# Reordering ScalarE's evictions and TensorE's projection in the attention chunks of an eight-core kernel

## The chip, the cores and the metric

The kernel runs on all 8 cores of one Trainium2 chip, four images of a batch of 32 on each core. The metric is the device time of the slowest core, in microseconds (us).

## The reference

Two residual layers on an image batch `x` of shape 32 x 128 x 48 x 48. The first is a dynamic convolution (a generated 3 x 3 kernel per image) on the group-normalised image. The second, where the change is, is Nystrom attention with 8 heads of 16 channels, n = 2304 tokens and m = 64 landmarks:

```python
q, k, v = split(seq @ w_qkv);  q = q * d ** -0.5
q_land, k_land = means of q and k over n / m tokens
attn1 = softmax(q @ k_land.T)          # n x m
attn2 = softmax(q_land @ k_land.T)     # m x m
attn3 = softmax(q_land @ k.T)          # m x n
out = attn1 @ pinv(attn2) @ (attn3 @ v) + conv33(v)
x = x + (out @ w_out + b_out)
```

`pinv` is an iterated pseudo-inverse whose scale needs the whole batch, so every core works it out before its own attention.

## The kernel before

After the convolution phase and the pseudo-inverse phase comes `phase_attention`, in which each core goes through its four images one after the other. Each image has two stages. In the first (`scores3`, `token_max`, `values3`) tokens are taken 256 at a time. In the second, which the change edits, the 2304 tokens are taken in `NCH` = 6 chunks of `CW` = 384 tokens. For images 0 to 2 these chunks also prepare the next image: its k, v and q projections, and the running maxima of its landmark scores. For the last image there is no next one, and the simpler `last_chunks` runs on TensorE and VectorE. ScalarE uses one `chunks(b, follows)` for both, with `follows` false for the last image.

Every engine has its program written out by hand, in order, and the engines meet at semaphores only. An engine does not pass an instruction that waits. In one chunk `c` with `follows`, the work is:

- **TensorE** (PE), in this order: `scores1` (L1677 and L1680, the four head pairs into PSUM banks 0 to 3); `project` k (L1739); `project` v (L1737); `turn_residual(c - 1)` (L1721, into bank 0; in chunk 0 `turn_wt`, L1688, instead); `landmark_max` 0 (L1751); `project` q (L1739); `project_out(c - 1)` (L1729, into bank 1); `landmark_max` 1 (L1751); in chunk 0 `pinv_values` (L1698); `landmark_max` 2 and 3 (L1755, into banks 2 and 3); `values1` (L1709 numerators, L1711 denominators).
- **ScalarE** (ACT): `exp1` of pairs 0 and 1 (L1488); eviction of k, in fp32 and again in bf16 (L1513, L1514); `exp1` of pairs 2 and 3 (L1488); eviction of v (L1510); in chunk 0 the copy of `wbd` (L1544); eviction of q (L1513, L1514); `projection_out(c - 1)` (L1531); in chunk 0 the copy of `W2` (L1551).
- **VectorE** (DVE): `add_residual(c - 1)` (L1419); the maxima of `landmark_max` 0 and 1 (L1393) and of 2 and 3 (L1396); `normalise(c)`: the reciprocal of the denominators (L1411), then the multiplication (L1413).
- **GpSimd** (POOL): two copies of v's halo (L1199, L1201) after v's eviction, and the addition of the projected chunk to the image (L1325).

The projections and `landmark_max` 0 and 1 share two auxiliary PSUM banks, taken in turn along the list `nxt`:

```python
nxt += [("k", c), ("v", c), ("m3", c * PAIRS), ("q", c), ("m3", c * PAIRS + 1)]
```

A use takes the other bank than the use before it, and waits until the use two places back was read (`aux_bank`). So k, `landmark_max` 0 and `landmark_max` 1 of one chunk go through one bank, v and q through the other. q waits for the eviction of v, and `landmark_max` 1 for VectorE's reduction of `landmark_max` 0.

Other waits near the change: `landmark_max` 2 waits for both exponentials of the chunk, as does `values1`; `values1` of a later chunk also waits for `normalise` of the chunk before (`nd_free`); `project_out(c - 1)` waits for `add_residual(c - 1)` (`y_ready`) and for ScalarE to have taken the projection before (`wo_taken`); `turn_wt` waits for the first exponential of chunk 0 and for VectorE's `wt`; `pinv_values` waits for `wbd`, and `values1` of chunk 0 for `W2`.

Of the kernel before, what the change touches and what calls it, by code (L numbers as in the profile page):

```python
# [1204 lines left out]
def phase_attention(nc, g):  # L1205
# [14 lines left out]
    with ExitStack() as ph:  # L1220
# [62 lines left out]
        def rt_banks(follows):  # L1283

            return (0, 1) if follows else (6, 7)
# [7 lines left out]
        @block.sync  # L1293
        def _(sp):
            def store(b):

                for first, stop in ((0, NCH),) if b + 1 < MINE else ((0, NCH - 2), (NCH - 2, NCH)):
                    sp.wait_ge(fin, b * NCH + stop)
                    cols = slice(CW * first, CW * stop)
                    sp.dma_start(out[b][:, cols], X1[:, b, cols]).then_inc(out_stored, 16)  # L1300

            for b in range(MINE):
                store(b)
            sp.wait_ge(out_stored, 16 * (MINE + 1))
# [159 lines left out]
        @block.scalar  # L1464
        def _(act):
            a = nc.scalar

            def norm(n, c):

                cols = slice(CW * c, CW * (c + 1))  # L1470
                a.activation(XN[:, cols], X1[:, n, cols], ACT.Identity, bias=NM2[:, n:n + 1], scale=R2[:, n:n + 1]).then_inc(xn_ready, 1)

            def exp3(b, u):

                act.wait_ge(sim_ready, b * ISSUED + (u + 1))
                if u >= 2:
                    act.wait_ge(av_tiles, b * NB + (u - 1))
                    act.wait_ge(summed, b * NB + (u - 1))
                slot = 2 * (u % 2)
                a.activation(E3[:, slot:slot + 2, :].rearrange("p t (j c) -> p j t c", j=PAIRS),  # L1480
                             PS[:, 0:PAIRS, 0:2 * S3].rearrange("p j (t c) -> p j t c", t=2), ACT.Exp).then_inc(sim_done, 1)

            def exp1(b, c, g):

                act.wait_ge(sim_ready, b * ISSUED + (NB + c + 1))
                if g == 0 and not (b == 0 and c < 2):
                    act.wait_ge(nd_ready, b * NCH + (c - 1))
                a.activation(E1[:, c % 2, 2 * g:2 * g + 2, :], PS[:, 2 * g:2 * g + 2, 0:CW], ACT.Exp).then_inc(sim_done, 1)  # L1488

            def residual(b, h):  # L1490

                bank, before = aux(b, ("res", h))
                act.wait_ge(aux_ready[bank], before + 1)
                if h == 0:
                    act.wait_ge(res_turned, b * NCH + NCH)
                a.copy(RES[:, :, DH * h:DH * (h + 1)], PS[:, AUX[bank], 0:NT * DH].rearrange("p (t d) -> p t d", d=DH)).then_inc(aux_free[bank], 1)

            def token_shift(b, c):

                bank, before = aux(b, ("m1t", c))  # L1500
                act.wait_ge(aux_ready[bank], before + 1)
                a.copy(tok_shift[:, CW * c:CW * (c + 1)], PS[0:M1_N, AUX[bank], 0:CW]).then_inc(aux_free[bank], 1)

            def project(b, what, c):

                bank, before = aux(b, (what, c))
                act.wait_ge(aux_ready[bank], before + 1)
                ps, cols = PS[:, AUX[bank], 0:CW], slice(CW * c, CW * (c + 1))
                if what == "v":
                    a.copy(VP[:, TPC * c:TPC * (c + 1), :], ps.rearrange("p (t d) -> p t d", t=TPC)).then_inc(aux_free[bank], 1)  # L1510
                    return
                dst, low, scale = (qT, qTb, QSCALE) if what == "q" else (kT, kTb, 1.0)
                a.mul(dst[:, cols], ps, scale)  # L1513
                a.mul(low[:, cols], ps, scale).then_inc(aux_free[bank], 1)  # L1514

            def landmark_shift(b):

                for j in range(2):
                    bank, before = aux(b, ("m3t", j))
                    act.wait_ge(aux_ready[bank], before + 1)  # L1520
                    for p in range(2):
                        row = ROWS * (2 * j + p)
                        last = a.copy(land_shift[row:row + 1, :], PS[0:1, AUX[bank], 128 * p:128 * (p + 1)])
                    last.then_inc(aux_free[bank], 1)

            def projection_out(b, c):

                act.wait_ge(wo_ready, b * NCH + (c + 1))
                if not (b == 0 and c < 2):
                    act.wait_ge(fin, b * NCH + (c - 1))  # L1530
                a.activation(Z[:, c % 2, :], PS[:, rt_banks(True)[1], 0:CW], ACT.Identity, bias=bo).then_inc(wo_taken, 1)  # L1531

            def chunks(b, follows):

                for c in range(NCH):
                    exp1(b, c, 0)
                    if follows:
                        project(b, "k", c)
                    exp1(b, c, 1)
                    if follows:  # L1540
                        project(b, "v", c)
                    if c == 0:
                        act.wait_ge(wt_turned, b + 1)
                        a.copy(wbd[:], PS[:, 0, 0:128]).then_inc(wbd_ready, 1)  # L1544
                    if follows:
                        project(b, "q", c)
                    if follows and c >= 1:
                        projection_out(b, c - 1)
                    if c == 0:
                        act.wait_ge(w2_ps, b + 1)  # L1550
                        a.copy(W2[:], PS[:, 1, 0:128]).then_inc(w2_ready, 1)  # L1551
                if follows:
                    for h in range(NH // 2):
                        residual(b, h)
                    projection_out(b, NCH - 1)
                    act.wait_ge(qbd_ready, b + 1)
                    landmark_shift(b)
                    for h in range(NH // 2, NH):
                        residual(b, h)

            for p in range(PAIRS):
                last = a.copy(IAb[ROWS * p:ROWS * p + 2, :, :], K[0:2, K_IA:K_IA + 2 * LM].rearrange("p (h m) -> p h m", h=2))
            last.then_inc(ia_ready, 1)

            def image(b, follows):

                for u in range(NB):
                    exp3(b, u)
                    if 1 <= u < 1 + NCH and follows:
                        norm(b + 1, u - 1)  # L1570
                    for c in turns_due(u):
                        token_shift(b, c)
                token_shift(b, NCH - 1)
                chunks(b, follows)

            images(act, image)

        @block.tensor
        def _(pe):
# [144 lines left out]
            def project_out(b, c, follows):  # L1724

                pe.wait_ge(y_ready, b * NCH + (c + 1))
                if c >= 1:
                    pe.wait_ge(wo_taken if follows else fin, b * NCH + c)
                mm(PS[:, rt_banks(follows)[1], 0:CW], wo, Y[:, c % 2, :], start=True, stop=True).then_inc(wo_ready, 1)  # L1729
# [36 lines left out]
            def chunks(b):  # L1766

                for c in range(NCH):
                    scores1(b, c, True)
                    if c == 0:  # L1770
                        token_shift(b, NCH - 1)
                        sums3(b)
                    pe.wait_ge(xn_ready, b * NCH + (c + 1))
                    project(b, "k", c)
                    project(b, "v", c)
                    if c == 0:
                        turn_wt(b)
                    else:
                        turn_residual(b, c - 1, True)
                    landmark_max(b, c, 0)  # L1780
                    project(b, "q", c)
                    if c >= 1:
                        project_out(b, c - 1, True)
                    landmark_max(b, c, 1)
                    if c == 0:
                        pinv_values(b)
                    landmark_max(b, c, 2)
                    landmark_max(b, c, 3)
                    values1(b, c)
                for h in range(2):  # L1790
                    residual(b, h)
                turn_residual(b, NCH - 1, True)
                for h in range(2, NH // 2):
                    residual(b, h)
                project_out(b, NCH - 1, True)
                landmark_shift(b)
                for h in range(NH // 2, NH):
                    residual(b, h)
# [114 lines left out]
```

## Time and profile before

| what | value |
| --- | --- |
| time, median of 3 runs | 762.54 us (761.67 to 764.02) |
| the profiled execution's own time | 762.62 us |
| its span on the slowest core (core 2) | 760.8 us |
| spans of the eight cores | 753.4 to 760.8 us |
| TensorE busy in the span | 644.0 us (85%) |
| VectorE busy | 554.3 us (73%) |
| ScalarE busy | 531.4 us (70%) |
| GpSimd busy | 399.9 us (53%) |

The span runs from the first to the last instruction of the slowest core; the profiled execution's time is 1.8 us longer than it. Busy shares are averages over phases that have different limits, so they don't say what a change in one stage is worth. Matmuls are pipelined: the record of one overlaps that of the next, so times are best read from start to start. An fp32 projection over 384 columns shows as two matmul records.

### The profile page before, as it was taken

How to read it: one execution, taken by the hardware profiler on the slowest of the kernel's cores; microseconds unless marked ns; L12 is line 12 of the kernel's file. 1: busy time of each engine (PE TensorE's matmuls, PEld its weight loads, DVE VectorE, ACT ScalarE, POOL GpSimd, SP SyncE). 2: the span in 40 equal slices, each digit the busy share in tenths (PEclk: the TensorE clock that was granted, in tenths of full speed). 3: DMA queues.
4: the chain of work that ended last, by engine and by line, in shares of the span. 5: the costliest groups of instructions: out<-in, count | busy, mean ns of one | idle time of the engine just before them, and what ended most of it. 6: DMA issues, size and time to landing. Idle time of an engine off the chain costs nothing. (4 is left out here: it accounts for less than half of the span.)

```text
span 760.8 us, 17888 instructions; the slowest of 8 cores (753.4 to 760.8 us)
## 1 busy us (share of the span) xinstructions
PE 644.0 (85%) x6782; PEld 369.6 (49%) x6806; DVE 554.3 (73%) x1145; ACT 531.4 (70%) x1189; POOL 399.9 (53%) x372
## 2 busy tenths in 40 slices
PE   1999888888998888886779888989898889988885
PEld 0444444444444444444348885544554455445531
DVE  2698888888888898866638995577457745774466
ACT  3599999999999999976447995655565557554530
POOL 2388889888888888864504532523252325222400
PEclk9999999999999999998999998999999999999988
DMA  8342333352333333000000000000100010001001
GB/s 253 125 141 110 126 125 126 106 178 101 116 122 126 126 125 125 3 1 1 0 1 1 1 1 2 3 1 1 64 2 1 1 64 2 1 1 64 3 1 63
DMA packets 7941, 45.94 MB, mean 60 GB/s; under 512 B 688, under 2 KB 2736, under 8 KB 3376
## 3 DMA queue, kind: packets, MB, share of 16 engines
q1 hardware_dynamic: 7856, 44.79, 16.9%
q8 instruction: 55, 0.90, 0.5%
q14 instruction: 30, 0.25, 0.1%
HBM read 40.07 MB, written 4.72 MB: 59 GB/s over the span
## 5 line engine op out<-in xcount | busy, mean ns | idle before, releaser
L717 PE MATMUL PS<-c_FP,c_Wd 128*64 128x288 f32 x768 | 108.3, 417 | 0.7 <-ACT c_FP L544 0.7
L349 DVE SCALAR_TENSOR_TENSOR X<-PS,c_bias_o,X 128x576 f32<-128x576 f32 x128 | 98.3, 803 | 2.0 <-PE PS L686 2.0
L368 DVE TENSOR_REDUCE c_raw<-X 128x3 f32<-128x768 f32 x96 | 86.9, 930 | 0.3 <-issue 0.2
L1383 DVE TENSOR_REDUCE M<-PS 128x8 bf16<-128x512 f32 x72 | 46.4, 687 | 55.3 <-remote 35.3
L254 POOL TENSOR_TENSOR c_hx<-X 128x1152 f32<-128x1152 f32 x32 | 84.2, 2631 | 3.8 <-DVE c_wcs L381 3.5
L704 PE MATMUL PS<-X,c_wcs 128*32 128x384 f32 (+1 forms) x768 | 78.4, 498 | 1.0 <-ACT c_FP L544 0.2
L1488 ACT ACTIVATE E<-PS 128x768 f32<-128x768 f32 x48 | 38.4, 813 | 52.8 <-PE PS L1680 52.8
L261 POOL TENSOR_TENSOR c_sum<-X 128x1152 f32<-128x1152 f32 x31 | 71.0, 2292 | 4.9 <-issue 4.6
L1411 DVE RECIPROCAL rec<-PS 128x384 f32<-128x384 f32 x24 | 61.4, 2558 | 16.8 <-PE PS L1711 16.8
L518 ACT ACTIVATE junk<-X 128x2304 bf16<-128x2304 f32 x32 | 68.8, 2149 | 2.7 <-DMA X<-in_x 2.0
L717 PEld LDWEIGHTS PS<-c_FP,c_Wd 128*64 128x64 f32 x768 | 52.1, 137 | 35.4 <-ACT c_FP L544 3.4
L529 ACT ACTIVATE junk<-X 128x2304 bf16<-128x2304 f32 x32 | 67.7, 2115 | 0.0
L544 ACT ACTIVATE c_FP<-PS,c_fb 128x384 f32<-128x384 f32 x96 | 54.0, 603 | 17.0 <-PE PS L704 16.9
L267 POOL TENSOR_TENSOR c_sum<-c_sum 128x576 f32<-128x576 f32 x31 | 40.6, 1309 | 34.5 <-DVE c_wcs L381 34.2
L1362 POOL TENSOR_TENSOR E<-E 128x512 f32<-128x512 f32 x32 | 40.6, 1270 | 33.2 <-ACT E L1480 33.2
L686 PE MATMUL PS<-c_Y,c_T 32*128 32x288 f32 x512 | 55.4, 447 | 1.3 <-DVE X L349 1.3
L570 ACT ACTIVATE c_ex<-PS,c_nmx 128x64 f32<-128x64 f32 x128 | 38.5, 313 | 21.2 <-DVE c_nmx L412 21.2
L1199 POOL COPY VH<-X 32x384 f32<-32x384 f32 (+1 forms) x24 | 11.5, 477 | 77.1 <-ACT X L1510 76.1
L1480 ACT ACTIVATE E<-PS 128x1024 f32<-128x1024 f32 x36 | 36.9, 1025 | 18.3 <-PE PS L1604 18.3
L980 POOL TENSOR_SCALAR V<-Q 128x512 f32<-128x512 f32 x24 | 20.1, 839 | 42.5 <-DVE Q L1041 22.6
L1739 PE MATMUL PS<-X,W 128*128 128x384 f32 x72 | 32.9, 538 | 11.3 <-ACT X L1510 11.3
L1393 DVE TENSOR_REDUCE pm<-PS 128x1 f32<-128x384 f32 x36 | 19.9, 554 | 26.6 <-PE PS L1751 26.6
(204 smaller groups left out, 1570.6 us busy)
## 6 DMA issues: line engine op xcount, KB each, us to landing
X<-in_x SPq DMA_DIRECT2D x32, 1152.0 KB, 5.2
out<-X SPq DMA_DIRECT2D x3, 1152.0 KB, 4.3
out<-X SPq DMA_DIRECT2D x1, 768.0 KB, 3.2
c_T<-in_tables SPq DMA_DIRECT2D x1, 609.5 KB, 10.6
TM<-in_skew SPq DMA_DIRECT2D x1, 512.0 KB, 8.0
TNP<-in_skew SPq DMA_DIRECT2D x1, 384.0 KB, 9.7
out<-X SPq DMA_DIRECT2D x1, 384.0 KB, 2.3
K<-in_consts SPq DMA_DIRECT2D x1, 377.0 KB, 8.6
```

The lines of the kernel that those rows point to most:

```text
L254: p.tensor_tensor(hx[:], X[:, u % XRING, 0:N // 2], X[:, u % XRING, N // 2:N], ALU.add).then_inc(x_half, 1)
L261: p.tensor_tensor(sum1[:], seg[:, :, 0:SEG // 2], seg[:, :, SEG // 2:SEG], ALU.add)
L349: v.scalar_tensor_tensor(out_rows(X1[:, b % MINE, :], half, par), PS[:, O_BANK + par:O_BANK + par + 3:2, 0:YCOLS].rearrange("p h (i w) -> ...
L368: v.tensor_reduce(raw2[:, n % 2, KK * k:KK * (k + 1)], part, axis=AX.XY, op=ALU.max)
L518: a.activation(junk[:, int(u == 1)], src, ACT.Square, scale=N ** -0.5, accum_out=st[:, u % 2, 2:3])
L529: a.activation(junk[:, 1], src, ACT.Square, scale=N ** -0.5, accum_out=st[:, b % 2, 3:4]).then_inc(x1_squared, 1)
L544: a.activation(FP[:, per * c:per * (c + 1), 1:WW + 1], PS[:, f_bank(c), F_COLS[c]].rearrange("p (i w) -> p i w", w=WW), ACT.Relu, bias=fb[ ...
L686: last = mm(PS[:, O_BANK + q, 0:YCOLS], wfz[rows, q, :], Y[rows, b % 2, YCOLS * half:YCOLS * (half + 1)], start=True, stop=True)
L704: last = mm(dst[:, WW * (first - per * c):WW * (last_ - per * c)], wcs[:, m % 2, :], rows[:, r0:r0 + 2 * (last_ - first) - 1:2, :], start= ...
L717: last = mm(PS[64 * h:64 * (h + 1), Y_BANK + half, Y_COLS], Wd[:, m % 2, 64 * dx:64 * (dx + 1)], FP[:, i0:i0 + 2 * per - 1:2, dx:dx + WW], ...
L1383: v.tensor_reduce(bass.AP(groups.tensor, groups.offset, [list(groups.ap[0]), [ROWS, PAIRS], [1, 2]]), PS[:, AUX[bank], :].rearrange("p (g ...
L1411: v.reciprocal(rec[:], PS[:, DEN_BANK, 0:CW])
```

## The change

On ScalarE the eviction of v, and in chunk 0 the copy of `wbd`, go ahead of the second exponential. On TensorE `landmark_max` 2 and 3 follow directly on 0 and 1, and `project_out(c - 1)` comes after all four; in chunk 0 `pinv_values` comes after them too. The order in which the auxiliary banks are taken, and the programs of VectorE and GpSimd, stay as they are.

```diff
                     exp1(b, c, 0)
                     if follows:
                         project(b, "k", c)
-                    exp1(b, c, 1)
-                    if follows:
                         project(b, "v", c)
                     if c == 0:
                         act.wait_ge(wt_turned, b + 1)
                         a.copy(wbd[:], PS[:, 0, 0:128]).then_inc(wbd_ready, 1)
+                    exp1(b, c, 1)
                     if follows:
                         project(b, "q", c)
...
                     landmark_max(b, c, 0)
                     project(b, "q", c)
-                    if c >= 1:
-                        project_out(b, c - 1, True)
                     landmark_max(b, c, 1)
+                    landmark_max(b, c, 2)
+                    landmark_max(b, c, 3)
                     if c == 0:
                         pinv_values(b)
-                    landmark_max(b, c, 2)
-                    landmark_max(b, c, 3)
+                    else:
+                        project_out(b, c - 1, True)
                     values1(b, c)
```

## Rows read from the trace of the kernel before

**Rows 1.** Windows: stage of image 0's chunks; busy us and count by engine, granted clock, DMA.
```profile
485.67:531.43 45.76, 40.73 (x306) 20.43 (x306) 31.91 (x42) 24.84 (x50) 13.80 (x23) 1.00 0.01 1
```
**Rows 2.** The chain that ended last, in image 0's chunk 3: start, length, what.
```profile
509.93 0.86 PE PS L1739 x2
...
511.68 0.70 ACT E L1488
512.38 0.38 ACT X L1510
...
512.80 0.91 PE PS L1739 x2
513.72 0.65 PE PS L1729 x2
514.36 0.16 PE PS L1751
514.52 0.33 PE PS L1755 x2
514.85 0.78 PE PS L1709 x8
515.63 0.65 PE PS L1711 x8
```
**Rows 3.** Timeline of VectorE, TensorE and GpSimd in the same chunk.
```profile
508.77 2.56 DVE L1411 RECIPROCAL rec<-PS 128x384 f32<-128x384 f32 x1 [0.30 <-PE PS L1711]
510.61 0.83 PE L1737 MATMUL PS<-W,X 128*128 128x128 f32 x6
512.05 0.56 DVE L1419 TENSOR_TENSOR Y<-PS,Y 128x384 f32<-128x384 f32 x1
512.52 0.55 DVE L1393 TENSOR_REDUCE pm<-PS 128x1 f32<-128x384 f32 x1
512.99 0.49 POOL L1199 COPY VH<-X 32x384 f32<-32x384 f32 x1 [4.29 <-ACT X L1510]
514.20 0.33 PE L1751 MATMUL PS<-junk,QBDb 128*128 128x384 bf16 x1
514.78 0.85 PE L1709 MATMUL PS<-E,W 128*32 128x384 f32 x8
516.34 2.56 DVE L1411 RECIPROCAL rec<-PS 128x384 f32<-128x384 f32 x1 [0.29 <-PE PS L1711]
```
**Rows 4.** Timeline: VectorE in image 0's chunks 0 and 1, the two reciprocals.
```profile
493.82 2.56 DVE L1411 RECIPROCAL rec<-PS 128x384 f32<-128x384 f32 x1 [0.61 <-PE PS L1711]
...
501.19 2.56 DVE L1411 RECIPROCAL rec<-PS 128x384 f32<-128x384 f32 x1 [0.30 <-PE PS L1711]
```
**Rows 5.** Timeline of the last image: a matmul that waits for VectorE.
```profile
734.43 0.56 DVE L1413 TENSOR_TENSOR Y<-PS,rec 128x384 f32<-128x384 f32 x1
...
735.14 0.85 PE L1709 MATMUL PS<-E,W 128*32 128x384 f32 x8 [0.41 <-DVE Y L1413]
```
**Rows 6.** Timeline of image 1's chunk 0.
```profile
566.02 0.82 ACT L1488 ACTIVATE E<-PS 128x768 f32<-128x768 f32 x1
566.29 0.30 PE L1688 MATMUL PS<-K,wt 128*128 128x128 f32 x1 [0.40 <-DVE wt L1406]
...
567.07 0.31 ACT L1544 COPY wbd<-PS 128x128 f32<-128x128 f32 x1
567.26 0.91 PE L1739 MATMUL PS<-X,W 128*128 128x384 f32 x2 [0.50 <-ACT X L1510]
...
568.01 0.33 PE L1751 MATMUL PS<-junk,QBDb 128*128 128x384 bf16 x1
...
568.26 0.66 PE L1698 MATMUL PS<-wbd,ZT 64*64 64x32 f32 x16
...
568.97 0.27 ACT L1551 COPY W<-PS 128x128 f32<-128x128 f32 x1
```
**Rows 7.** Timeline of the last image's chunk 0: ScalarE's idle time before `W2`.
```profile
721.80 0.27 ACT L1551 COPY W<-PS 128x128 f32<-128x128 f32 x1 [0.83 <-PE PS L1698]
```
**Rows 8.** One line of VectorE in the pseudo-inverse: duration ns min/median/max.
```profile
L1034 DVE SCALAR_TENSOR_TENSOR V<-CQ,V x24: 678/1092/1124, 406.0 to 455.9; 128x512 f32<-128x512 f32 x24
```

## The prediction

> **What bounds the kernel now.** I went from the page to the busy time by stage, then to the chain that ended last, then to the timeline of one chunk. By stage, a chunk stage of an image that has a next one takes 45.76 us with TensorE busy in 40.73 of it at granted clock 1.00, which is the 2.4 GHz level [rows 1]; three of the four images have such a stage (one row stands for them), and the edit can gain something only there. TensorE isn't short of work, but it isn't full either, so the chain has to say what holds it.
>
> The chain through chunk 3 of image 0 [rows 2] passes from TensorE (projection of k) to ScalarE (k's two evictions, the second exponential for 0.70, v's eviction for 0.38), back to TensorE for q (0.91), and stays there: output projection 0.65, maxima 0.16 and 0.33, numerators and denominators 0.78 and 0.65, next scores. So q waits for v's eviction, because the two share an auxiliary bank, and v's eviction stands behind an exponential that q doesn't need. VectorE's reciprocal starts 7.57 us after the one before [rows 3]; that is the period, and it repeats in chunks 2 to 5 of each of the three images. From chunk 0's reciprocal to chunk 1's it is 7.37 [rows 4].
>
> **The change part by part.** Nothing is added or removed: the same instructions, waits and transfers, in another order. No DMA is issued by the moved steps, and SP's queue isn't passed.
>
> *ScalarE, chunks 1 to 5.* v's matmuls end at 510.61 + 0.83 = 511.44 [rows 3], before ScalarE comes free of k at 511.68 in the chain's terms [rows 2], so v's eviction can take the exponential's place at once, from 511.68 to 512.06. q then starts at 512.10 where it started at 512.80: 0.70 earlier. The exponential now runs beside q; who waits for it is `landmark_max` 2 and `values1`, both behind q in TensorE's order. It ends at 512.06 + 0.70 = 512.76 and q at 512.10 + 0.91 = 513.01, so its cover is q itself; without that cover its 0.70 would come back whole.
>
> *What is late next.* `landmark_max` 1 is now the first instruction behind q, and it writes the bank that VectorE must first clear by reducing `landmark_max` 0. Before, the output projection stood between them. VectorE reduces only after `normalise` and `add_residual` of the chunk before: from the reciprocal's start at 508.77 to the end of that reduction at 512.52 + 0.55 = 513.07 is 4.30 us [rows 3], and nothing in the edit makes it shorter. Without a wait `landmark_max` 1 would end at 513.01 + 0.16 = 513.17. With it, its start is 513.07 plus a hand-over. For the hand-over I take 735.14 - (734.43 + 0.56) = 0.15 from a matmul that does wait for VectorE [rows 5]: it starts at 513.22 and ends 0.33 later at 513.55, so 0.38 of the 0.70 is lost again. Everything behind it on TensorE stands with it: two maxima, the output projection, the numerators, the next scores. So the new period is a loop through VectorE and TensorE:
>
> - reciprocal to the end of the reduction: 4.30
> - hand-over: 0.15
> - from the start of `landmark_max` 1 to that of what follows the three maxima: 0.58, as from 514.20 to 514.78 now [rows 3]
> - the output projection: 0.91 as a projection takes when its weights could not be loaded ahead (q after its wait, from its start to its end), against 0.65 when they could [rows 2]
> - numerators and denominators: 0.65 + 0.65; the first falls from 0.78 because its waits are now met under a projection of 0.65 and not under a maximum of 0.16
> - to the next reciprocal: 0.06, as from 515.63 + 0.65 = 516.28 to 516.34 [rows 2, 3]
>
> Sum 7.30 us. I take 0.91 with the gap because k, the other fp32 projection that follows bf16 matmuls, takes 0.86 where 0.65 is the price of a hidden one [rows 2]; 0.58 and 0.91 together put 0.18 on the path, k's row 0.21. The low end has those weights loaded under the maxima: the projection ends at 513.22 + 0.33 + 0.33 + 0.65 = 514.53, and the period is 7.12. The high end keeps 0.78 for the numerators as well: 7.43.
>
> The Trainium skill ("TensorE: Matmul & The Clock Gate", Part 2, step-by-step) says that weight loads are pulled ahead of matmuls in flight while the matmuls themselves stay in program order. By its first half the sum would be 7.12; by its second half the held `landmark_max` 1 holds all behind it. The row of k at 0.86 disagrees with a free pull-ahead in this program, so the row decides.
>
> The output projection itself comes later in the chunk. Its result is taken by ScalarE, which by then has only q's evictions ahead of it, and the next scores wait for that taking with 1.3 us of numerators and denominators as cover, for one activation over as many columns as v's eviction (0.38 in the chain). Its operand, `add_residual`, ends at 512.61 [rows 3], long before. The maxima 2 and 3 reach VectorE about a microsecond earlier than before, which only widens their margin to the next scores. These edits cost nothing.
>
> Chunks 2 to 5 gain 7.57 - 7.30 = 0.27 each, chunk 1 gains 7.37 - 7.30 = 0.07.
>
> *Chunk 0.* Here the second exponential goes behind v's eviction and behind `wbd`, which waits for `turn_wt`. By rows 6 that matmul ends at 566.29 + 0.30 = 566.59; `wbd` would run from about 566.62, the exponential from 566.81 (0.31 less the 0.12 by which activations overlap, 0.82 against 0.70 [rows 2, 6]) to 567.63, where it ended at 566.84: 0.79 late. Queued behind it are q's evictions, `W2`, and on TensorE `landmark_max` 2. That one starts at about 567.75 (a hand-over of 0.12, an estimate a little under that of rows 5), the next 0.16 later, `pinv_values` 0.25 after that (as 568.01 to 568.26 now) at 568.16, to end at 568.82; `W2` follows at 568.87 against 568.97. That is a gain of 0.10: q starts 0.51 earlier (566.75, behind `turn_wt` and a maximum of 0.16, against 567.26), the exponential's lateness takes most of it back, and the maxima no longer cover `W2`, but they no longer stand behind `pinv_values` either. Bounds: -0.2 if `W2`'s 0.27 is exposed without return, +0.5 if q's lead survives whole. In this chunk each 0.1 us by which VectorE's `wt` is late would be late for the exponential too.
>
> *Last image.* `wbd` goes ahead of the second exponential, which needs 0.82 at most; ScalarE sits idle for 0.83 between `wbd` and `W2` [rows 7]. Nothing, at worst 0.1.
>
> Sum: 3 x (4 x 0.27 + 0.07 + 0.10) = 3 x 1.25 = 3.75 us. Against the profiled execution's own 762.62 (0.08 above the median of the runs shown) that is 758.9 us.
>
> **The rivals.**
>
> 1. *The whole wait goes.* If VectorE's reduction comes in time for `landmark_max` 1, each of chunks 1 to 5 gains 0.70: 3 x (5 x 0.70 + 0.10) = 10.8, 751.8 us. For it: the chain names only ScalarE. Against it: 4.30 us of VectorE work starting at 508.77.
> 2. *The loop at its short end*, 7.12: 3 x (4 x 0.45 + 0.25 + 0.10) = 6.5, 756.2 us. It is what the pull-ahead of weights would give.
> 3. *The change does little.* Each hand-over in the new order is paid in full, the loop is 7.43: 3 x (4 x 0.14 - 0.06 + 0.10) = 1.8, 760.8 us; with chunk 0 at its lower bound 761.7. TensorE's wait for v's eviction has then turned into one for the reduction.
> 4. *Slower: GpSimd beside VectorE.* v's eviction ends 0.70 earlier, so the first halo copy moves from 512.99 to 512.29 and falls on `add_residual` (512.05 to 512.61) and the reduction, which now set the period. Before it fell behind both. L1034, which runs beside a GpSimd operation in the pseudo-inverse, takes 1.09 us in the middle and 0.68 at its shortest [rows 8]: a stretch of 0.41. One such stretch in the loop makes it 7.71: chunks 2 to 5 lose 0.14 each, chunk 1 0.34, in all 3 x (0.56 + 0.34 - 0.10) = 2.4, 765.0 us. It decides from 0.25 per chunk on. Against it: L1034 has both inputs in SBUF; `add_residual` has one there and one in PSUM, the reduction only PSUM.
>
> The Trainium skill ("SBUF — State Buffer", Who interferes with whom) says that VectorE contends with GpSimd only with two SBUF inputs or in a two-port mode. By that rule rival 4's price is zero; L1034 agrees with its first half, and no row here shows `add_residual` beside a GpSimd copy.
>
> **How the numbers follow.** My forecast has 0.42, rival 1 0.08, rival 2 0.23, rival 3 0.17, rival 4 0.10. The likeliest gives 758.9 us, by itself 757.3 to 760.3 (the loop between 7.21 and 7.37, chunk 0 near its value). The range from 755.0 to 762.3 takes in rivals 2 and 3 with chunk 0's bounds and leaves out rivals 1 and 4: 0.82. About 0.3%, 2.3 us, is what a measurement of this kernel can tell from no change: below 760.25 is faster. Nearly all of the forecast's 0.42 and rivals 1 and 2 lie there: 0.71. Rival 3 and the forecast's edge are within it: 0.20. Rival 4, mostly beyond 764.8, and mishaps like it: 0.09.
>
> **What would show it.** Right: q starts straight behind `landmark_max` 0; in chunks 1 to 5 the chain runs from the reciprocal through L1413, L1419 and L1393 into L1751, and TensorE's wait before the second L1751 is put down to VectorE; reciprocals are 7.1 to 7.45 us apart in chunks 2 to 5, and the chunk stage falls from 45.76 to about 44.5. The weights' term is right if the output projection takes about 0.9 from its load to its end. Wrong: reciprocals 6.9 apart with ScalarE and q in the chain (rival 1); L1419 or L1393 longer than 0.56 (rival 4); `W2` of chunk 0 more than 2.7 us behind `turn_wt`, where it is now (566.29 to 568.97); or a granted clock under 1.00 in the stage, which nothing in these rows announces.

## The result, and the profile after

The changed kernel took 756.96 us in the median of 4 runs (755.29 to 757.93), against 762.11 for the kernel before (4 runs, 760.86 to 764.02). The ratio is 0.9927 with a 95% interval of 0.9902 to 0.9952: 5.6 us faster, between 3.7 and 7.5. The forecast was 758.9, in a range of 755.0 to 762.3. Ratios, here and below, leave out executions in which the cores of one die ran at a lower clock and took longer; medians don't.

The slowest core is not the same one in both profiles (core 2 before, core 0 after), and the cores come out of the earlier phases up to 8.5 us apart, so I compare a stretch that doesn't depend on this: from VectorE's first reciprocal in image 0's chunk stage (L1401) to the same instruction of the last image. It holds the three chunk stages that the change edits and is nearly the same on every core: 231.11 to 231.23 us before, 225.03 to 225.11 after. The stretch is 6.07 us shorter. I call it *the stretch* below. What follows it, the last image's chunks to the end, took 42.2 to 45.2 us before and 42.6 to 45.6 after, by core.

In code and profile after, TensorE's lines stand one number lower than before (L1739 is L1738, and so on).

Image 0's chunk stage by windows (the columns of [rows 1]) takes 43.82 where it took 45.76, with TensorE about as busy as before (41.06 us against 40.73), still at granted clock 1.00:

```profile
486.15:529.97 43.82, 41.06 (x307) 19.63 (x306) 31.81 (x42) 25.55 (x50) 13.39 (x22) 1.00 0.01 1
```

The chain that ended last, through chunk 3 of image 0, answers to [rows 2]:

```profile
508.54 2.56 DVE rec L1411
...
511.18 0.56 DVE Y L1413
...
511.83 0.56 DVE Y L1419
512.38 0.47 DVE pm L1393
512.86 0.05 issue
512.91 0.34 PE PS L1750
513.24 0.33 PE PS L1754 x2
513.57 0.65 PE PS L1728 x2
514.21 0.78 PE PS L1708 x8
515.00 0.69 PE PS L1710 x8
...
515.71 2.56 DVE rec L1411
```

ScalarE and the projections of k and q have left the chain. It is a loop now: VectorE's reciprocal, product, residual and the reduction of maximum 0, then TensorE's maximum 1 (L1750) and all that is queued behind it. Reciprocals stand 7.17 us apart where they stood 7.57 apart [rows 3]; from chunk 0 to chunk 1 they stand 7.17 apart where it was 7.37 [rows 4]. The timeline of the same chunk shows the steps one by one:

```profile
511.13 0.49 ACT L1510 COPY X<-PS 128x384 f32<-128x384 f32 x1
511.49 0.84 ACT L1488 ACTIVATE E<-PS 128x768 f32<-128x768 f32 x1
511.68 0.91 PE L1738 MATMUL PS<-X,W 128*128 128x384 f32 x2
511.83 0.56 DVE L1419 TENSOR_TENSOR Y<-PS,Y 128x384 f32<-128x384 f32 x1
511.86 0.49 POOL L1199 COPY VH<-X 32x384 f32<-32x384 f32 x1 [3.01 <-ACT X L1510]
512.30 0.55 DVE L1393 TENSOR_REDUCE pm<-PS 128x1 f32<-128x384 f32 x1
512.91 0.34 PE L1750 MATMUL PS<-junk,QBDb 128*128 128x384 bf16 x1 [0.32 <-DVE pm L1393]
513.24 0.35 PEld L1728 LDWEIGHTS PS<-Y,W 128*128 128x128 f32 x2
513.40 0.81 PE L1728 MATMUL PS<-Y,W 128*128 128x384 f32 x2
```

v's eviction (L1510) runs ahead of the exponential (L1488). q (L1738) starts at once behind it, 2.25 us after k's start at 509.43 where it was 2.94 (509.86 to 512.80), and maximum 1 then stands 0.32 us for VectorE's reduction. GpSimd's halo copy now runs beside the addition (L1419), which still takes 0.56. The output projection's weights (L1728, PEld) are loaded at 513.24, while the maxima run.

### The profile page after: what moved, and what is told of

It is laid out like the page before. It is cut to its first block and busy times, and to the rows that moved or that the text cites. A ratio compares the mean times of both kernels' runs of the same rounds, so it can differ in the third digit from the quotient of the medians.

```text
span 756.1 us, 17912 instructions; the slowest of 8 cores (749.6 to 756.1 us)
## 1 busy us (share of the span) xinstructions
PE 651.0 (86%) x6806; PEld 370.0 (49%) x6806; DVE 554.7 (73%) x1145; ACT 532.7 (70%) x1189; POOL 398.8 (53%) x372
## 5 line engine op out<-in xcount | busy, mean ns | idle before, releaser
L717 PE MATMUL PS<-c_FP,c_Wd 128*64 128x288 f32 x768 | 106.5, 411 | 0.7 <-ACT c_FP L544 0.7
L1488 ACT ACTIVATE E<-PS 128x768 f32<-128x768 f32 x48 | 38.9, 821 | 46.7 <-PE PS L1679 46.7
L1325 POOL TENSOR_TENSOR X<-X,Z 128x384 f32<-128x384 f32 x18 | 17.9, 997 | 46.9 <-ACT Z L1531 46.9
L523 ACT ACTIVATE c_junkm<-c_hx 128x1152 bf16<-128x1152 f32 x32 | 38.6, 1207 | 0.6 <-POOL c_hx L254 0.6
```

The lines of the kernel that those rows point to most:

```text
L717: last = mm(PS[64 * h:64 * (h + 1), Y_BANK + half, Y_COLS], Wd[:, m % 2, 64 * dx:64 * (dx + 1)], FP[:, i0:i0 + 2 * per - 1:2, dx:dx + WW], ...
```

## The experiments

Each ratio is to the kernel before as it was timed beside that run. Its median was 764.56 us beside both halves, VectorE's swap and the doubled reduction in the full change; 763.50 beside the other two doubled reductions and the first run with the maxima early; 765.40 beside the last two runs. Line numbers of one instruction differ by up to two from kernel to kernel.

**ScalarE's half alone.** TensorE keeps the order of before.

```diff
 exp1(b, c, 0)
 project(b, "k", c)
-exp1(b, c, 1)
 project(b, "v", c)
 # chunk 0: wait for wt_turned, copy wbd
+exp1(b, c, 1)
 project(b, "q", c)
```

> ScalarE's half alone: the eviction of v (and wbd) ahead of the second exponential, TensorE in the order of before, with the output projection between q and maximum 1. Theory L (after the change, a chunk is a loop through VectorE: reciprocal, Y, residual, reduction of maximum 0, and only then maximum 1): the output projection fills the time until that reduction is done, nothing waits for it, and each of chunks 1 to 5 keeps nearly the whole 0.70: reciprocals about 6.9 us apart, some 750 to 753 us, faster than the full change. Rival T (TensorE's new order carries a good part of the gain): no better than the full change, 757 us or more, reciprocals at 7.2 or above.

Measured: 750.55 us, ratio 0.9823 (0.9782 to 0.9864), 13.5 us faster than before and so more than the full change. The stretch is 219.23 to 219.56 us on the eight cores, 11.9 shorter than before. Timeline of VectorE, maximum 1 and the scores' weight load in image 1's chunk 2:

```profile
572.22 2.56 DVE L1411 RECIPROCAL rec<-PS 128x384 f32<-128x384 f32 x1 [0.30 <-PE PS L1710]
575.97 0.55 DVE L1393 TENSOR_REDUCE pm<-PS 128x1 f32<-128x384 f32 x1
576.94 0.33 PE L1750 MATMUL PS<-junk,QBDb 128*128 128x384 bf16 x1
577.78 1.01 DVE L1396 TENSOR_REDUCE pm<-PS 128x1 f32<-128x384 f32 x2
579.09 2.56 DVE L1411 RECIPROCAL rec<-PS 128x384 f32<-128x384 f32 x1 [0.30 <-PE PS L1710]
579.12 0.34 PEld L1676 LDWEIGHTS PS<-X,KBD 32*128 32x128 f32 x8 [0.80 <-issue]
```

The reduction of maximum 0 ends at 576.52 and maximum 1 starts at 576.94, with no wait: the output projection fills the time. Reciprocals are 6.87 apart, so the whole 0.70 is kept. Theory L holds and rival T falls: the order on TensorE, added to ScalarE's, makes the kernel slower.

**TensorE's half alone.** ScalarE keeps the order of before.

```diff
 project(b, "q", c)
-project_out(b, c - 1)      # chunks 1 to 5
-landmark_max 1
-pinv_values(b)             # chunk 0
-landmark_max 2, 3
+landmark_max 1, 2, 3
+pinv_values(b) in chunk 0, else project_out(b, c - 1)
 values1(b, c)
```

> TensorE's half alone: all four maxima ahead of the output projection, ScalarE in the order of before. Theory L: q still waits for v's eviction behind the exponential, the same matmuls stand behind q in another order, reciprocals stay 7.5 to 7.65 us apart, 761 to 763 us. Rival T: a good part of the gain is here, 760 us or less.

Measured: 760.46 us, ratio 0.9952 (0.9931 to 0.9974). The stretch is 229.62, 1.5 shorter than before. That lies between what I wrote for theory L (no change, 761 to 763) and for rival T (760 or less). The reciprocals are 7.37 apart in chunks 2 to 5, not 7.57, and the timeline shows why:

```profile
574.25 1.01 DVE L1396 TENSOR_REDUCE pm<-PS 128x1 f32<-128x384 f32 x2
575.31 0.83 PE L1711 MATMUL PS<-E,K 128*32 128x384 f32 x8
576.07 0.31 PEld L1677 LDWEIGHTS PS<-X,KBD 32*128 32x128 f32 x8 [0.62 <-issue]
576.20 2.56 DVE L1411 RECIPROCAL rec<-PS 128x384 f32<-128x384 f32 x1 [0.94 <-PE PS L1711]
583.58 2.56 DVE L1411 RECIPROCAL rec<-PS 128x384 f32<-128x384 f32 x1 [0.94 <-PE PS L1711]
```

The reduction of maximum 3 ends at 575.26. The scores' weights are loaded at 576.07, 0.07 before the denominators (L1711) end at 576.14. With ScalarE's half alone they are loaded only at 579.12, after the denominators' end at 579.02 and 0.33 behind the end of the reduction of maximum 3 at 578.79. In the kernel before, the same gap lay ahead of the scores in the chain. The profile puts it down to "issue". That it is a wait for that reduction (`pair_free`) was at this point only argued; the run with the maxima early, below, tests it. The scores wait for ScalarE's taking of the projection too (`wo_taken`), but that isn't the gap: with TensorE's half alone it ends closer to the reciprocal, 0.87 ahead of it (575.33 to 576.20) where it was 1.25 before (515.09 to 516.34), and the gap is gone. In chunk 0 this half costs 0.31: from L1401 to the first reciprocal 6.72 us against 6.41, because `W2`'s eviction isn't covered by the maxima any more: TensorE stands 0.36 for it. 3 x (4 x 0.20 - 0.31) is the 1.5.

**VectorE's reduction ahead of the addition**, on top of the full change.

```diff
+landmark_max(b, c, (0,))
 add_residual(b, c - 1)     # chunks 1 to 5
-landmark_max(b, c, (0, 1))
+landmark_max(b, c, (1,))
 landmark_max(b, c, (2, 3))
```

> The full change, and on VectorE the reduction of maximum 0 goes ahead of the residual's addition. Theory L: the loop loses the addition (0.56, less some waiting for maximum 0), maximum 1 no longer waits, reciprocals fall from 7.165 to about 6.85 to 6.95 us, some 752 to 754 us. Rival P (the 7.165 is what TensorE's order costs by itself, VectorE's reduction only happens to end there): no change, 756 to 758 us, reciprocals at 7.1 to 7.2.

Measured: 755.92 us, ratio 0.989 (0.9854 to 0.9927); the period is as written, the time is above the 752 to 754 that I wrote. By the times this run is not told apart from the full change (0.9902 to 0.9952). By the stretch it is: 220.8, 4.3 shorter. The profiled execution took 752.02; why others took up to 757.4 is not known. Timeline, image 1's chunk 2:

```profile
574.13 2.56 DVE L1411 RECIPROCAL rec<-PS 128x384 f32<-128x384 f32 x1 [1.07 <-PE PS L1711]
577.34 0.56 DVE L1393 TENSOR_REDUCE pm<-PS 128x1 f32<-128x384 f32 x1
577.99 0.56 DVE L1419 TENSOR_TENSOR Y<-PS,Y 128x384 f32<-128x384 f32 x1
578.01 0.33 PE L1751 MATMUL PS<-junk,QBDb 128*128 128x384 bf16 x1
578.60 0.91 PE L1729 MATMUL PS<-Y,W 128*128 128x384 f32 x2
581.01 2.56 DVE L1411 RECIPROCAL rec<-PS 128x384 f32<-128x384 f32 x1 [1.07 <-PE PS L1711]
```

Maximum 1 follows q without a wait and the period is 6.88. So the 7.17 of the full change is VectorE's order, not what TensorE's order costs by itself: rival P falls. The addition now ends at 578.55, the output projection starts at 578.60, and it takes 0.91, the price I had given it: here its operand really is late.

**The reduction of maximum 0 done twice**, in the full change, in the kernel before and in ScalarE's half alone. The extra result goes to a scratch column.

```diff
 if p == 0:
+    tensor_reduce(rden[:, 0, 0:1], PS[...])   # the same input
     tensor_reduce(pm3[:, p, c:c + 1], PS[...])
```

> The full change with the reduction of maximum 0 done twice on VectorE (the first result goes to a scratch column). Theory L: the reduction is on the loop, so 0.48 per chunk comes back in chunks 1 to 5 and somewhat less in chunk 0: reciprocals at 7.6 to 7.7 us, 763 to 765 us. Rival P: VectorE has a second of slack in each chunk, no change, 756 to 758 us.

> The kernel before with the reduction of maximum 0 done twice. Theory L: in the order of before the output projection stands between q and maximum 1, 1.1 us lie between the reduction's end and maximum 1, so 0.48 more are free: reciprocals 7.55 to 7.6, 761 to 764 us. Rival P (VectorE's share of the chunk is what counts): +0.48 per chunk, 768 us or more.

> ScalarE's half alone with the reduction of maximum 0 done twice. Theory L: the output projection still covers most of the longer reduction, which ends at about 4.78 behind the reciprocal where maximum 1 starts at 4.72: reciprocals rise from 6.87 by at most 0.2 to 7.05, 751 to 754 us, against 0.46 in the full change. Rival P: +0.48 per chunk as in the full change, 757 us or more.

Measured in the full change: 764.57 us, ratio to the kernel before 1.0016 (0.9993 to 1.0039). The stretch is 233.17, 8.1 longer than with the full change; the whole gain is gone. Reciprocals, image 1:

```profile
577.07 2.56 DVE L1413 RECIPROCAL rec<-PS 128x384 f32<-128x384 f32 x1 [0.94 <-PE PS L1712]
580.82 0.55 DVE L1394 TENSOR_REDUCE rden<-PS 128x1 f32<-128x384 f32 x1
584.69 2.56 DVE L1413 RECIPROCAL rec<-PS 128x384 f32<-128x384 f32 x1 [0.94 <-PE PS L1712]
```

They are 7.62 apart: 0.46 more, all of the added instruction. In the kernel before the same instruction costs nothing: 764.54 us, ratio 1.001 (0.9983 to 1.0037), the stretch 231.2 to 231.4, reciprocals 7.57 apart (578.08 to 585.65). With ScalarE's half alone it was 754.3 us, ratio 0.9879 (0.9862 to 0.9895), just above what I wrote. There the reciprocals of chunks 2 to 5 are 6.98 apart, 0.11 more; chunk 1 pays 0.19 (6.99 against 6.80), and chunk 0, which has no output projection to cover it, 0.46 (6.27 against 5.81). 3 x (4 x 0.11 + 0.19 + 0.46) = 3.3 is what the stretch grew by. VectorE's busy share in the chunk says nothing about this: the same 0.47 us is free, nearly free or paid in full, by what TensorE issues between q and maximum 1.

**Maxima 2 and 3 early.** ScalarE's half, and in chunks 1 to 5:

```diff
 project(b, "q", c)
-project_out(b, c - 1)
-landmark_max 1
 landmark_max 2, 3
+project_out(b, c - 1)
+landmark_max 1
 # VectorE reduces 0, 2, 3, 1 in place of 0, 1, 2, 3
```

> ScalarE's half of the change, and in chunks 1 to 5 TensorE issues maxima 2 and 3 behind q, then the output projection, then maximum 1; VectorE reduces 0, 2, 3, 1. Theory G (the gap ahead of the next scores, put down to issue, is a wait for the reduction of maximum 3, whose release the load of the scores' weights follows by 0.33 us): the reduction comes early enough, the gap of 0.13 and the slower first scores (0.93 against 0.86) go, reciprocals 6.65 to 6.7 us apart against 6.87 with ScalarE's half alone, 747 to 749 us, the fastest. Rival N (the gap is what so many waits cost on TensorE whatever their state): 6.85 to 6.9, 750 to 752 us. Rival W (maxima 2 and 3 now come so early that they wait for the second exponential): over 6.9.

Measured: 750.57 us, ratio 0.9828 (0.9808 to 0.9847). Timeline, image 1's chunk 2:

```profile
573.18 2.56 DVE L1411 RECIPROCAL rec<-PS 128x384 f32<-128x384 f32 x1 [0.90 <-PE PS L1712]
577.43 1.02 DVE L1396 TENSOR_REDUCE pm<-PS 128x1 f32<-128x384 f32 x2
579.71 0.31 PEld L1678 LDWEIGHTS PS<-X,KBD 32*128 32x128 f32 x8 [0.62 <-issue]
579.85 2.56 DVE L1411 RECIPROCAL rec<-PS 128x384 f32<-128x384 f32 x1 [0.90 <-PE PS L1712]
```

The reduction of maximum 3 ends at 578.45, more than a microsecond ahead, and the period is 6.67: 0.20 less than with ScalarE's half alone, as theory G had it. The same waits in the same number cost nothing when they are met early, so rival N falls, and so does rival W, who had over 6.9. The stretch is 216.42 to 216.50, 2.8 shorter. But the time is that of ScalarE's half alone and not the 747 to 749 of theory G. The two kernels were run again side by side:

> The kernel with maxima 2 and 3 early, side by side with ScalarE's half alone on one chip. From the first reciprocal of image 0 to that of the last image its three chunk stages took 216.4 us on every core against 219.3, but the slowest core's time was the same (750.57 and 750.55), with the last image at a lower granted clock on four of eight cores. Theory H (the clock of the last image came out so by chance): 747 to 749 us, 2 to 3 less than ScalarE's half alone. Rival S (the shorter stage itself brings the lower clock): equal to it within 1 us again, the tail of the slowest core 44 us or more.

> ScalarE's half alone again, beside the kernel with maxima 2 and 3 early. Theory H: 750 to 751 us, 2 to 3 us more than its neighbour, its stage at 219.3 and its tail at 42.5 to 43.1. Rival S: equal to its neighbour within 1 us.

Measured: 751.83 us, ratio 0.9813 (0.9772 to 0.9853), with the maxima early, and 752.8, ratio 0.983 (0.9792 to 0.9867), with ScalarE's half alone. These don't tell the two apart. The stretches came out again as before (216.4 to 216.6 and 219.2 to 219.5). What follows the stretch did not agree so well: with the maxima early, three cores of eight took 44.8 to 45.2 us at a granted clock of 0.79 (the mean of the stretch shown; 1.00 is 2.4 GHz) in this profile (in the first, four took 43.6 to 45.2 at 0.79 or 0.80); with ScalarE's half alone seven of eight took 42.4 to 43.1 and one 44.1. Two cores of the second profile with the maxima early (cores 1 and 4), from the last image's L1401 to the end:

```profile
702.77:747.60 44.83, 28.81 (x203) 11.82 (x203) 26.82 (x27) 9.61 (x15) 0.00 (x0) 0.79 0.07 27
```

```profile
699.46:741.60 42.14, 26.80 (x203) 10.71 (x203) 26.82 (x27) 9.61 (x15) 0.00 (x0) 0.84 0.07 29
```

The instructions are the same in number, and VectorE and ScalarE are as busy; TensorE's records are longer at the lower clock. The gain of 2.8 is made in the chunk stages. The slowest core, by which the time goes, gave it back outside them, and not only in the last image: in the two pairs of profiles the slowest core of the kernel with the maxima early reached the stretch 2.0 and 1.1 us later than its neighbour's (488.49 against 486.46, 489.53 against 488.41), and took 0.9 and 1.2 longer after it (43.58 against 42.68, 43.64 against 42.46). Both kernels run the same program up to the chunk stage, which begins under 2 us ahead of the stretch.

Theory H's 747 to 749 did not come, and the two kernels are within 1 us as rival S said, though the slowest core's last image took 43.6 and not 44 or more. What rival S gives as the cause, the shorter stage, isn't needed for the lower clock: with the reduction doubled in the kernel before, whose stretch is among the longest, six of eight cores took 43.9 to 45.6 us at 0.79 or 0.80, against eight of sixteen in the two profiles with the maxima early and none of sixteen in those of ScalarE's half alone. What brings the lower clock stays open.

## Why the prediction was right, and where not

- **v's eviction takes the exponential's place, q starts 0.70 earlier: right.** In chunks 1 to 5 the exponential runs beside q and nobody waits for it. Alone, this edit gives 0.70 in each of chunks 2 to 5.
- **Maximum 1 then waits for VectorE, and the chunk is a loop through both: right.** The chain shows it in place of ScalarE; taking the addition out of the loop gave 0.29 per chunk back, adding a reduction cost 0.46.
- **The size of the loop: off, 7.30 against 7.17.** From the reciprocal to the reduction's end 4.32 (forecast 4.30). The hand-over took 0.05, not 0.15. From maximum 1's start to the output projection's end it took 514.21 - 512.91 = 1.30, not 1.49: the projection's weights were loaded while the maxima ran, and it paid 0.65. Numerators and denominators took 0.78 + 0.69, not 1.30; the numerators kept the price that I had let fall. Errors of -0.10, -0.19 and +0.17, with +0.02 and -0.04 for the rest, add up to -0.14: that the sum came this close is in part luck, as errors of 0.29 one way met 0.17 the other. In 15 chunks the 0.13 make 2.0 of the 2.3 us by which the gain was more than forecast.
- **The row of k was the wrong one to price the output projection by.** The output projection cost the path the 0.65 of rival 2 and not my 0.91, and the loop is nearer to rival 2's 7.12, which had the hand-over and the numerators wrong as I had. My sign for it, 0.9 from the load to the end, came out (513.24 to 514.21) and shows nothing, as the load ran beside the maxima. The Trainium skill's "TensorE: Matmul & The Clock Gate" (Part 2, step-by-step), which has weight loads pulled ahead of matmuls in flight, was borne out by the load at 513.24. k itself still takes 0.85 from the end of its scores to its own end in this kernel (509.49 to 510.34); what holds its load back was not tried.
- **"These edits cost nothing", of the maxima 2 and 3: a step that failed in its reason.** I took the earlier maxima to widen a margin that was there. There was none: in the kernel before, the next scores waited for the reduction of maximum 3, and TensorE's half alone won 0.20 in each of chunks 2 to 5 by ending that wait. The chain of the kernel before has it as a gap under the name "issue", and I passed over it; below it stand the timeline's lines of the reduction and the load:

```profile
515.63 0.65 PE PS L1711 x8
516.28 0.14 issue
516.41 0.93 PE PS L1677 x8
```

```profile
515.04 1.01 DVE L1396 TENSOR_REDUCE pm<-PS 128x1 f32<-128x384 f32 x2
516.38 0.34 PEld L1677 LDWEIGHTS PS<-X,KBD 32*128 32x128 f32 x8 [0.80 <-issue]
```

This miss moved nothing in my sum: the new loop doesn't pass through the scores, and maximum 1 stands 0.32 for VectorE, more than the 0.20. It did hide what each half is worth. The halves give 0.70 and 0.20; together they give only 0.41, because the moved output projection uncovers maximum 1.

- **Chunk 0: right in kind.** From L1401 to the first reciprocal 6.41 before, 6.23 after in images 1 and 2 (6.31 in image 0): a gain of 0.18 for a forecast 0.10. It is ScalarE's gain of 0.60 (5.81 in its half alone) less what TensorE's order costs there.
- **Last image: not told.** Its eight times spread over 3 us in either kernel, with medians of 42.9 before and 43.0 after; this can't test a worst case of 0.1.
- **Sum.** 3 x (4 x 0.41 + 0.21) + 0.10 + 2 x 0.18 = 6.0 by the rows, 6.07 by the stretch, 5.6 by the times, for a forecast of 3.75. The median of 756.96 lies in the range, but outside the 757.3 to 760.3 that I gave the likeliest case by itself.
- **The rivals.** The whole wait does go (rival 1), but not in this change: rival 1 was priced at a gain of 10.8, and ScalarE's half alone, with TensorE in its old order, shortens the stretch by 11.9. Rival 3's loop of 7.43 did not come. Rival 4 is out: the halo copy fell on the addition as said, and L1419 stayed at 0.56. That agrees with the Trainium skill's "SBUF — State Buffer" (Who interferes with whom), by which a VectorE operation with at most one SBUF input, outside the two-port modes, doesn't contend with GpSimd.

## What to carry to other kernels

When an edit frees an instruction from one wait, look at what stands between it and the next buffer that it or its followers must get back: an unrelated matmul in that place may be the cover. Two reorderings that each help can cost each other their gain, so time the halves too. A gap named "issue" ahead of an instruction with several waits may be a wait: look for the last of its releasers, and whether the gap keeps its length to that one.

## What the runs showed that I had not expected

- The load of the scores' weights follows the end of the last reduction by 0.33 us in two kernels: 516.05 to 516.38 in the kernel before and 578.79 to 579.12 with ScalarE's half alone. TensorE has further waits queued behind that one, long met. When the reduction ends early the load lies ahead of the denominators' end. The wait for maximum 0's reduction, with one wait, is followed after 0.05.
- The last image's time goes along with the granted clock: 42.0 to 45.6 us over the cores of the profiles, the longest (44.8 and more) at 0.78 and 0.79, the others mostly at 0.84 to 0.87, where the stretch before it runs at 1.00 on every core of every profile. Which of the two follows the other is not shown.
